# A hypergraph convolution with layer norm: the incidence matrix turned by a transposing DMA instead of TensorE

### Which function is being tuned?

```python
H  = (adj != 0)                       # incidence, 256 x 256
w  = adj[:, 0, :]                     # weight of each hyperedge
Be = 1 / H.sum(axis=1)                # nodes per hyperedge
Dn = 1 / (H @ w)                      # per node
conv(x, W, b) = Dn * (H @ (Be * (H^T @ (x @ W^T)))) + b
h = layer_norm(relu(conv(x, W1, b1))) * gamma + beta
y = conv(h, W2, b2)
out = layer_norm(x + (y + x))
```

### What does the change do?

From graph 2 on, a transposing DMA on SyncE's queue reads `h` and writes `h_cols`, and ScalarE makes `ht` from `h_cols` in SBUF; graphs 0 and 1 keep TensorE's transposes. `h` and `h_cols` have two buffers each. VectorE makes `h` between the two `v` tiles, where it made it ahead of both. ScalarE rounds x of graph j+2 at the end of slot j, where it rounded x of graph j+1 between the two relus of slot j.

```diff
--- before.py
+++ after.py
@@ -92,7 +92,8 @@
         x_hi = sb("x_hi", [P, CT, DI], F32R)
         x_lo = sb("x_lo", [P, CT, DI], F32R)
         r = sb("r", [P, CT, DH])
-        h = sb("h", [P, CT, C], BF16)
+        h = [sb(f"h{j}", [P, CT, C], BF16) for j in range(2)]
+        h_cols = [sb(f"h_cols{j}", [P, CT, ET, P], BF16) for j in range(2)]
 
 
         x_in = [sb(f"x_in{j}", [P, CT, DI]) for j in range(2)]
@@ -201,6 +202,7 @@
         h_done = sem("h_done")
         edge_w_done = sem("edge_w_done")
         T_done = sem("T_done")
+        h_turned = [sem(f"h_turned{j}") for j in range(2)]
         A_tile = sem("A_tile")
         P_done = sem("P_done")
         Z_tile = sem("Z_tile")
@@ -267,6 +269,10 @@
 
             return 16 * m + 16 * (j // 2 + 1)
 
+        def turns(m, j):
+
+            return 16 * m + 16 * (j // 2)
+
         def wait(eng, s, value):
 
             if not isinstance(value, int) or value > 0:
@@ -305,6 +311,11 @@
                 if known(m, j):
                     sp.dma_start(adj_in[j % 2][:, :, :], adj_rows[2 * m + j]).then_inc(adj_loaded[j % 2], 16)
 
+            def turn_h(m, j):
+                sp.dma_start_transpose(h_cols[j % 2][:, :, :, :].rearrange("p t k c -> p (t k) c"),
+                                       h[j % 2][:, :, :].rearrange("p t e -> p (t e)")) \
+                  .then_inc(h_turned[j % 2], 16)
+
             def rows(a):
 
                 return a.rearrange("(a d) -> a d", a=1).broadcast_to([P, a.shape[0]])
@@ -322,9 +333,12 @@
             load_x(0, 1)
 
             def slot(m, j):
-                if known(m, j + 4) and known(m, j + 2):
+                if known(m, j + 2):
+                    wait(sp, ht_tile, tiles(m, j, 1))
                     wait(sp, h_done, ones_(m, j + 2))
                     load_adj(m, j + 4)
+                    if number(m, j) not in (-2, -1):
+                        turn_h(m, j + 2)
                 if known(m, j + 3) and known(m, j + 1):
                     wait(sp, x_hi_done, ones_(m, j + 1))
                     wait(sp, x_lo_done, ones_(m, j + 1))
@@ -346,7 +360,7 @@
                 wait(pe, ht_tile, tiles(m, j - 1, 1))
                 for t in range(CT):
                     for k in range(ET):
-                        ins = pe.transpose(t_ps[:, k, t * P:(t + 1) * P], h[:, t, k * P:(k + 1) * P],
+                        ins = pe.transpose(t_ps[:, k, t * P:(t + 1) * P], h[j % 2][:, t, k * P:(k + 1) * P],
                                            ident_b[:, :])
                 ins.then_inc(T_done, 1)
 
@@ -495,7 +509,7 @@
                     build_a(m, j + 1)
                 if known(m, j):
                     transpose_r(m, j)
-                if known(m, j + 2):
+                if number(m, j) in (-2, -1):
                     transpose_h(m, j + 2)
                 if known(m, j + 1):
                     aggregate_x(m, j + 1)
@@ -688,8 +702,11 @@
 
             def incidence(m, j):
                 wait(dve, adj_loaded[j % 2], loads(m, j))
-                wait(dve, T_done, ones_(m, j - 1))
-                dve.tensor_scalar(h[:, :, :], adj_in[j % 2][:, :, :], 0.0, None,
+                if number(m, j) in (2, 3):
+                    wait(dve, T_done, ones_(m, j - 2))
+                else:
+                    wait(dve, h_turned[j % 2], turns(m, j - 2))
+                dve.tensor_scalar(h[j % 2][:, :, :], adj_in[j % 2][:, :, :], 0.0, None,
                                   ALU.not_equal).then_inc(h_done, 1)
 
             def edge_weight(m, j):
@@ -740,10 +757,11 @@
                 last = known(m, j - 1) and not known(m, j)
                 if known(m, j + 1) and i != -1:
                     edge_weight(m, j + 1)
+                if known(m, j):
+                    conv1_out(m, j, 0)
                 if known(m, j + 2):
                     incidence(m, j + 2)
                 if known(m, j):
-                    conv1_out(m, j, 0)
                     conv1_out(m, j, 1)
                     stats1(m, j, 0)
                     if i != 0:
@@ -838,12 +856,19 @@
             def incidence(m, j, k):
 
                 if k == 0:
-                    wait(act, T_done, ones_(m, j))
+                    if number(m, j) in (0, 1):
+                        wait(act, T_done, ones_(m, j))
+                    else:
+                        wait(act, h_turned[j % 2], turns(m, j))
                     wait(act, A_tile, tiles(m, j - 1, 1))
                     wait(act, hb_lo_done, ones_(m, j - 1))
                     wait(act, hb_hi_done, ones_(m, j - 1))
                     wait(act, edge_n1_done, ones_(m, j - 1))
-                act.activation(ht[:, k, :], t_ps[:, k, :], ACT.Copy,
+                if number(m, j) in (0, 1):
+                    source = t_ps[:, k, :].rearrange("p (t c) -> p t c", t=CT)
+                else:
+                    source = h_cols[j % 2][:, :, k, :]
+                act.activation(ht[:, k, :].rearrange("p (t c) -> p t c", t=CT), source, ACT.Copy,
                                accum_out=edge_n[:, k:k + 1]).then_inc(ht_tile, 1)
 
             def y_high(m, j, t):
@@ -900,8 +925,6 @@
                 i = number(m, j)
                 if known(m, j):
                     relu(m, j, 0)
-                if known(m, j + 1) and i != -1:
-                    x_high(m, j + 1)
                 if known(m, j):
                     relu(m, j, 1)
                 if known(m, j + 1):
@@ -919,7 +942,7 @@
                     incidence(m, j + 2, 1)
                 if known(m, j + 1):
                     p_high(m, j + 1)
-                if i == -2:
+                if known(m, j + 2):
                     x_high(m, j + 2)
                 if i == -1:
                     setup_beta()
```

### What did one profiled run look like?

How to read it: one execution, slowest core, us unless ns; L and a number is a source line. 1 busy time by engine, 2 the same in 40 slices (tenths; PEclk the granted TensorE clock), 3 DMA queues, 4 the chain that set the end, 5 groups by cost and what they waited for, 6 DMA issues and landing times.

```text
span 358.7 us, 10695 instructions
## 1 busy us (share of the span) xinstructions
PE 342.5 (95%) x2964; PEld 339.5 (95%) x2964; DVE 319.9 (89%) x1082; ACT 245.5 (68%) x588; POOL 217.7 (61%) x268
## 2 busy tenths in 40 slices
PE   3899999999999999999999999999999999999982
PEld 2799999999999999999999999999999999999971
DVE  4789899999999999999999999999999999999984
ACT  4375576777667676776767777667677766767644
POOL 3657656555765665567566556765755576566430
PEclk9999999999999999999999999999999999999997
DMA  7412221222222122122211212222122222110002
GB/s 241 158 60 60 60 85 44 81 67 83 88 88 82 50 73 77 69 88 88 82 64 58 88 58 88 88 88 59 58 88 61 85 88 88 58 44 14 29 32 88
DMA packets 15261, 27.33 MB, mean 76 GB/s; under 512 B 1648, under 2 KB 2320, under 8 KB 15248
## 3 DMA queue, kind: packets, MB, share of 16 engines
q1 hardware_dynamic: 15248, 27.17, 23.7%
HBM read 18.78 MB, written 8.39 MB: 76 GB/s over the span
## 4 chain that ended last, share of the span: by engine, by line
PE 92%; DVE 4%; ACT 1%; issue 1%; DMA 1%; ACTq 0%; DVEq 0%
PE zr L398 17%; PE ys L424 16%; PE aps L380 9%; PE zr L403 8%; PE ys L429 8%; PE qs L441 8%; PE zr L412 7%; PE aps L363 4%; PE aps L365 4%; PE aps L385 4%; PE qs L446 4%; PE ts L349 2%; DMA adj_in<-in_adj_dram 1%; DVE r_lo L647 1%; DVE hb_lo L727 0%
## 5 line engine op out<-in xcount | busy, mean ns | idle before, releaser
L973 POOL TENSOR_TENSOR hb_hi<-ht,edge_inv 128x512 fp32r<-128x512 f32 x32 | 33.4, 1043 | 75.9 <-DVE edge_inv L714 75.9
L398 PE MATMUL zr<-w_hi,p_hi 128*128 128x256 f32 x256 | 65.5, 280 | 0.8 <-ACT p_hi L880 0.8
L398 PE MATMUL zr<-w_lo,p_hi 128*128 128x256 f32 x256 | 65.4, 279 | 0.0
L996 POOL TENSOR_TENSOR x_lo<-x_in,x_hi 128x512 fp32r<-128x512 f32 x32 | 41.3, 1290 | 36.4 <-ACT x_hi L892 36.4
L424 PE MATMUL ys<-w_hi,r_hi 128*128 128x256 f32 x256 | 61.9, 278 | 0.5 <-ACT r_hi L863 0.5
L424 PE MATMUL ys<-w_lo,r_hi 128*128 128x256 f32 x256 | 61.7, 277 | 0.0
L852 ACT CAST y_hi<-y 128x256 fp32r<-128x256 f32 x64 | 26.1, 407 | 50.8 <-DVE y L666 50.8
L858 ACT ACTIVATE r<-v 128x512 f32<-128x512 f32 x64 | 40.3, 630 | 26.0 <-DVE v L565 25.9
L966 POOL TENSOR_TENSOR y_lo<-y,y_hi 128x256 fp32r<-128x256 f32 x64 | 47.4, 741 | 13.7 <-ACT y_hi L852 11.6
L571 DVE BATCH_NORM_STATS2 st<-r 128x6 f32<-128x512 f32 x64 | 44.2, 691 | 10.1 <-ACT r L858 9.8
L403 PE MATMUL zr<-w_hi,p_lo 128*128 128x256 f32 x256 | 50.7, 280 | 0.0
(11 more groups left out here) (89 smaller groups left out, 1010.9 us busy)
## 6 DMA issues: line engine op xcount, KB each, us to landing
adj_in<-in_adj_dram SPq DMA_DIRECT2D x32, 256.0 KB, 2.7
x_in<-in_x_dram SPq DMA_DIRECT2D x32, 256.0 KB, 2.6
out_dram<-out_sb SPq DMA_DIRECT2D x32, 256.0 KB, 2.0
w_in<-in_L_gnn_W_dram SPq DMA_DIRECT2D x2, 512.0 KB, 5.0
gamma_all<-in_L_gnn_gamma_dram SPq DMA_DIRECT2D x1, 256.0 KB, 6.0
b_all<-in_L_gnn_b_dram SPq DMA_DIRECT2D x1, 256.0 KB, 9.2
beta_all<-in_L_gnn_beta_dram SPq DMA_DIRECT2D x1, 256.0 KB, 9.3
b_all<-in_L_gnn_b_dram SPq DMA_DIRECT2D x1, 128.0 KB, 8.3
```

The lines of the kernel that those rows point to most:

```text
L398: pe.matmul(z_ps[t][:, cols], p_hi[:, k, at], w[:, k, cols], start=(k == 0 and w is w1_hi), stop=False)
L996: pool.tensor_tensor(x_lo[:, :, :], x_in[j % 2][:, :, :], x_hi[:, :, :].bitcast(F32), ALU.subtract).then_inc(x_lo_done, 1)
```

### How long did it take before?

| | before |
|---|---|
| median of the runs | 360.54 us |
| profiled execution, its own time | 360.65 us |
| its span | 358.7 us |
| mean granted TensorE clock | 0.993 |
| TensorE busy | 342.5 us, 95% |
| VectorE busy | 319.9 us, 89% |
| ScalarE busy | 245.5 us, 68% |
| GpSimd busy | 217.7 us, 61% |

### Faster or slower?

Change in run time: -1.8%.

| | before | after |
|---|---|---|
| median of the runs | 360.48 us (7 runs) | 353.97 us (7 runs, 353.66 to 355.80) |
| profiled execution, its own time | 360.65 us | 355.80 us |
| its span | 358.7 us | 353.9 us |
| TensorE busy | 342.5 us | 334.7 us |
| VectorE busy | 319.9 us | 330.8 us |

The ratio is 0.982, with a 95% interval of 0.9802 to 0.9837: 6.5 us faster. The distance from graph to graph is taken at the first transpose of r in each slot: from 33.57 to 334.72 us over 29 graphs before, from 35.40 to 329.93 us after. 29 times the difference of 0.228 us is 6.6 us, as much as the medians differ by. The profiled execution of after is the slowest of its seven. It loses 1.8 us ahead of the steady graphs (35.40 against 33.57); its end, behind the last graph, is as long as before.

The account below looks back on a forecast made before the run. The prediction took the kernel to be bound by TensorE: 360.5 less 8.1 us for the removed transposes gives 352.4, plus a little for waits the shorter slot uncovers, so 353 us, with a range of 350 to 368.

Parts of the forecast that it names:

- TensorE bounds the kernel, so what leaves its stream is worth its whole width, as long as nothing new arrives late: Whole kernel: 92% of the last-ending chain of waits is TensorE's matmuls, VectorE 4%, so removed TensorE work counts in full.
- The x product can move up by nearly all of the 0.27 us, as a_lo and node_w are ready: TensorE behind the removed transposes: the first tile's a_lo and node_w are ready at about 179.6; the transposes span 179.69 to 179.96.
- The two moves are no cost and give a little air: VectorE and ScalarE: making the incidence matrix later and moving x's rounding cost nothing on the path and give both air.
- The incidence matrix was to be made 0.34 us later and the second v to end where it did: VectorE's slot: incidence matrix behind the first v, 0.34 us later; second v's end unchanged, first relu can start earlier.
- 30 x 0.27 = 8.1 us: TensorE's stream: graphs 2 to 31 each lose four bf16 transposes holding it 0.27 us, 8.1 us in all.
- The turn lands in 3 to 5 us and hides: Transposing DMA behind the load of adj: issued near 177.5, estimated at 3 to 5 us, hidden; ScalarE wants it at 181.13.
- About 5.3 us are free before TensorE stands: Behind the turn's issue: 3.6 us until ScalarE wants it, plus some 1.8 us between p_hi's end and the next hidden layer.
- The strongest rival: Turn lands some 6 us after issue, ScalarE delays p_hi, 30 slots of 0.6 us, about 371 us; slower overall given 0.26.

### Why was the prediction right in time, and where a step of it was wrong?

**The time.** It said 353 us, 350 to 368, from 360.5 less 8.1 us for four transposes per graph that leave TensorE. Measured were 353.97 us, against 360.48. The direction and the size hold.

**TensorE bounds the kernel, so what leaves its stream is worth its whole width, as long as nothing new arrives late.** That is the step that failed, as an account of the cause. Without those transposes, and with nothing in their place and nothing moved, the kernel took 359.82 us, 0.95 us less than before. With the transposing DMA in their place and neither move it took 359.25 us. A TensorE that is never idle in the trace of the kernel before was not the only limit: behind it ran a second loop, less than 0.04 us shorter per graph (10.349 against 10.384 us). By the order of the waits it goes from the x product through the hidden layer, the first v and the first relu to the rounding of x and its low part, which the next x product needs; only its last link was tried by itself.

**The x product can move up by nearly all of the 0.27 us, as a_lo and node_w are ready.** The prediction looked at VectorE's two results and left out another that this product needs, GpSimd's low part of x (`x_lo`). In the kernel before, ScalarE rounded x (`x_hi`) between the two relus, GpSimd took the rest from it, and TensorE filled the time until that was there with the transposes of the incidence matrix. The slot of the kernel before shows it:

```profile
177.37 0.60 ACT L892 CAST x_hi<-x_in 128x512 fp32r<-128x512 f32 x1
...
178.19 1.29 POOL L996 TENSOR_TENSOR x_lo<-x_in,x_hi 128x512 fp32r<-128x512 f32 x1 [1.16 <-ACT x_hi L892]
...
178.82 0.90 PEld L412 LDWEIGHTS zr<-ident,r 128*128 128x128 f32 x8
...
179.96 0.19 PEld L380 LDWEIGHTS aps<-a_hi,x_hi 128*128 128x128 f32 x1
```

The low part ended at 179.48, 0.48 us ahead of the product, and 0.38 us in every other slot. Wherever TensorE stood for the low part in other kernels, that distance was 0.40 to 0.45 us, so next to nothing of the 0.27 us was free. Without the transposes TensorE stood about as long as they had taken: the x product began 1.07 to 1.26 us after the transposes of r, where it had been 1.14. A kernel with the DMA and the later rounding took 352.72 us; with the low part of x made late in it by another order on GpSimd alone it took 358.84 us, and in 21 of 26 slots the product followed the end of the low part by 0.41 to 0.44 us.

**The main cause of the measured outcome is thus a pair:** the transposes leave TensorE, 0.27 us per graph, and the low part of x comes early enough for the next product to close the gap. Either half alone gives 0 to 1.5 us (the two moves alone 360.49 us against 360.77, the DMA alone 359.25, neither transposes nor DMA 359.82); together they give 6.5 us.

**The two moves are no cost and give a little air.** Without the DMA they cost nothing, 360.49 against 360.77 us. But beside the DMA they carry some 5 us, which the forecast did not see: that the change held them, and the time came out as said, is luck. One is enough. With the DMA and only the later rounding of x the kernel took 352.72 us, with the DMA and only the incidence matrix between the v tiles 353.60. The incidence matrix was to be made 0.34 us later and the second v to end where it did. The 0.34 us is the distance between two starts in the kernel before (175.72 and 176.06 us); the first v, behind which it goes, takes 0.74 us, and with `h` at 0.66 us the second v ended 0.98 us ahead of the transposes of r in place of 1.23.

**30 x 0.27 = 8.1 us.** Measured were 0.228 us per graph over 29 graphs, 6.6 us. With the incidence matrix put back in front and x rounded late, it was 10.384 - 10.115 = 0.27 us per graph, the predicted width. So the missing 0.04 us go with the place of the incidence matrix between the v tiles: `h` takes 0.66 us or more there in place of 0.41, VectorE is 97% busy, and the x product starts right behind `node_w`, 0.12 us after it. The two medians (353.97 and 352.72 us) come from different chips; by their ratios to before, 0.982 and 0.978, the intervals overlap, and the difference per graph is read from one profile of each.

**The turn lands in 3 to 5 us and hides.** It landed in 3.0 us in the median (2.4 to 3.8) from its issue, and ScalarE stood for it once among the steady graphs. The issue itself held SyncE's queue for 1.19 us, which cost nothing here. Of the Trainium skill, "DMA: Bandwidth & Descriptors", "Rules for kernel authors", says to issue a transfer early, do compute and wait on its semaphore late. By that rule the turn is placed well, and the trace agrees, with that one wait of 0.7 us.

**About 5.3 us are free before TensorE stands.** Not as much. A second turn for each graph, which held ScalarE up by 0.63 us each time, took the kernel to 357.49 us, 10.264 us per graph in place of 10.156. In its trace VectorE made `h` in 1.11 us in the mean in place of 0.73, and the x product, 0.12 us behind `node_w`, started 0.1 us later against the transposes of r. By this reading the lateness reached TensorE through VectorE's work on the incidence matrix and not, as the prediction counted, through `p_hi` and the next hidden layer; it is of one trace and was not tried by itself.

**The strongest rival,** a turn that lands 6 us after issue and delays the hidden layer, did not come about.

Open is how much VectorE's own stand of 0.34 us before the second statistics costs beside the DMA. The kernel of 352.72 us with a copy on ScalarE that puts it back took 371.65 us, but most of that came from a clash of VectorE and GpSimd; its undisturbed slots, 10.17 to 10.27 us apart against 10.115, put it at 0.06 to 0.16 us per graph.

### What carries over to other kernels?

Work on the bounding engine can be filling a wait. Before counting its width as gain, list every semaphore of the operation behind it, GpSimd's and ScalarE's too, and see for each how far ahead it comes; where the time that the nearest has in hand is less than the width, the gain needs that producer moved as well. And a move that gives nothing alone may be what makes another one pay, so the parts of a change should be timed alone and together.

### What did the runs show of the hardware?

A transposing DMA of 128 x 512 bf16 from SBUF to SBUF, issued behind a load of 256 KB on the same queue, took 1.19 us of the issuing queue and landed 3.0 us after its issue in the median (2.4 to 3.8, 30 issues). Two of them in a row were issued 1.24 us apart (177.21 and 178.45 us).

VectorE's `tensor_scalar` from float32 to bf16 (`h`, 0.41 us alone) and GpSimd's product (`hb_lo`, 1.04 us alone) excluded each other. They overlap in 274 steady slots of the ten traces. In the 138 in which `hb_lo` went first, `h` ended 0.28 to 0.29 us after the end of `hb_lo`, whenever it had started, and so took up to 1.30 us. In the 136 in which `h` went first, `hb_lo` ended 0.89 to 0.90 us after the end of `h`, and took up to 1.35 us. In one slot of the changed kernel `hb_lo` starts at 174.52 us and ends at 175.56, and `h` starts at 175.18 and ends at 175.84. In the kernel with the extra copy on ScalarE, `h` lost nearly 0.9 us in 18 of 28 slots, which were 11.0 to 11.2 us apart where the others were near 10.2: most of the way from 352.72 to 371.65 us. The order turned on a few hundredths of a microsecond: `h` lost with `hb_lo` recorded 0.03 us ahead, and in other slots still won at 0.04 us, so a small shift elsewhere can cost 0.9 us per graph.

Of the Trainium skill, "SBUF — State Buffer", "SBUF: two separate sides", calls the port pair that these two engines share an "exclusive lock": whichever starts first, a VectorE operation in a two-port mode or one of GpSimd, has it for the whole instruction, and the other fully blocks. The trace agrees in that the second one's end hangs on the first one's end alone, 0.28 us behind it for `h` and 0.90 us for `hb_lo`; in which mode `h` runs no trace shows.

The releaser that a trace names can be the neighbour of the true one. In several slots the x product was put down to `a_lo` where `x_lo` held it. What told them apart was a distance that stays the same while TensorE stands: 0.40 to 0.45 us from the end of GpSimd's `x_lo` where that held it, 0.12 us from the end of VectorE's `node_w` where that did.
